# A layer of attention and experts: the b2 terms on ScalarE and GpSimd, another place of b2's transfer, another order of the scores

## What was changed

The shares leave VectorE. ScalarE multiplies b2 of an expert by the weights (four 128x128 activations, `Copy` with a scale for each token), into a ring of 3 tiles, or, for a batch's first expert, into the batch's sum. GpSimd adds the ring's tiles to the sum. VectorE adds the sum to the result once for each batch. b2 is loaded behind group 6. On some sides of the attention's steps the scores for the maxima are made ahead of the transposed scores; counted by the condition, and where both kinds exist, these are side 1 of steps 8, 12, 16, 20, 24, 28 and side 0 of steps 16 and 24.

```diff
-W1_BEHIND, W2_BEHIND, B2_BEHIND = (1, 2), (3, 4, 5, 6), 7
+W1_BEHIND, W2_BEHIND, B2_BEHIND = (1, 2), (3, 4, 5, 6), 6
-SHARES_BEFORE = {7: [(0, 3)]}
-SHARES_AFTER = {2: [(0, 0)], 3: [(0, 1), (0, 2)], 8: [(0, 4)], 9: [(0, 5), (0, 6)], 10: [(0, 7)], 11: [(1, 0), (1, 1)],
-                12: [(1, 2)], 13: [(1, 3), (1, 4)], 14: [(1, 5)], 15: [(1, 6)], 16: [(1, 7)]}
+SHARES_BEHIND = {2: (0, 1, 2), 3: (3, 4, 5), 9: (6, 7), 10: (8, 9), 11: (10, 11), 12: (12, 13), 13: (14,), 14: (15,)}
+SHARE_RING = 3
+SHARE_ADDED = {11: 0, 15: 1}
+def shares_into_ring(i):
+    return i - i // E - 1
...
+            def sum_share(i):
+                b, n = i // E, shares_into_ring(i)
+                pool.wait_ge(share_made, i + 1)
+                if i % E > 1:
+                    pool.wait_ge(share_summed, n)
+                pool.tensor_tensor(b2_sum[b][:, :, :], b2_sum[b][:, :, :], share[:, n % SHARE_RING, :, :], ALU.add)\
+                    .then_inc(share_summed, 1)
...
+            for i in range(B * E):
+                if i % E:
+                    sum_share(i)
...
+            def maxima_first(t, side):
+                return t % QT == 0 and t < STEPS and (side == 1 or t % (2 * QT) == 0 and t >= 4 * QT)
...
                 for side in range(2):
-                    if b_step:
+                    if b_step and not maxima_first(t, side):
                         score_t(w, 2 * side)
                         score_t(w, 2 * side + 1)
...
                         score(t, 2 * side)
                         score(t, 2 * side + 1)
+                    if b_step and maxima_first(t, side):
+                        score_t(w, 2 * side)
+                        score_t(w, 2 * side + 1)
...
+            def make_share(i):
+                b, e, n = i // E, i % E, shares_into_ring(i)
+                act.wait_ge(b2_in, 16)
+                act.wait_ge(weight_ready, b + 1)
+                if e and n >= SHARE_RING:
+                    act.wait_ge(share_summed, n - SHARE_RING + 1)
+                to = share[:, n % SHARE_RING, :, :] if e else b2_sum[b][:, :, :]
+                for q in range(QT):
+                    last = act.activation(to[:, q, :], b2_all[:, e, :], ACT.Copy, scale=weight[b][:, q, e:e + 1])
+                last.then_inc(share_made, 1)
...
                     act.activation(h(m), hidden_bank(m), ACT.Relu, bias=chunk_bias(m)).then_inc(h_ready, 1)
                 if n == 7:
                     exp_logits(1)
+                for i in SHARES_BEHIND.get(n, ()):
+                    make_share(i)
...
-            def add_share(b, e, outputs):
...
+            def add_shares(b, outputs):
+                dve.wait_ge(share_summed, (E - 1) * (b + 1))
                 dve.wait_ge(y_added, outputs)
...
+                dve.tensor_tensor(acc[b][:, :, :], acc[b][:, :, :], b2_sum[b][:, :, :], ALU.add).then_inc(shares_added, 1)
+                dve.wait_ge(shares_added, b + 1)
...
-                for b, e in SHARES_BEFORE.get(n, ()):
-                    add_share(b, e, n - Y_LAG)
                 add_expert(n - Y_LAG)
...
-                for b, e in SHARES_AFTER.get(n, ()):
-                    add_share(b, e, n - Y_LAG + 1)
+                if n in SHARE_ADDED:
+                    add_shares(SHARE_ADDED[n], n - Y_LAG + 1)
```

More of the change, by code:

```diff
@@ L107 @@
 SMALL_AFTER_OUT = {2: "ctx1_1", 3: "attn1", 4: "out1", 6: "x2_1"}
-SHARES_BEFORE = {7: [(0, 3)]}
-SHARES_AFTER = {2: [(0, 0)], 3: [(0, 1), (0, 2)], 8: [(0, 4)], 9: [(0, 5), (0, 6)], 10: [(0, 7)], 11: [(1, 0), (1, 1)],
-                12: [(1, 2)], 13: [(1, 3), (1, 4)], 14: [(1, 5)], 15: [(1, 6)], 16: [(1, 7)]}
-SHARES_BY = [E * (b + 1) for b in range(B)]
+SHARES_BEHIND = {2: (0, 1, 2), 3: (3, 4, 5), 9: (6, 7), 10: (8, 9), 11: (10, 11), 12: (12, 13), 13: (14,), 14: (15,)}
+SHARES = [i for n in SHARES_BEHIND for i in SHARES_BEHIND[n]]
+SHARE_RING = 3
+SHARE_ADDED = {11: 0, 15: 1}
+def shares_into_ring(i):
+    return i - i // E - 1
 SMALL_IN_DRAIN = [n for t in range(STEPS, SLOTS) for n in small_in_slot(t)]
@@ L243, in layer @@
         b2_all = sb("b2_all", [P, E, C])
+        share = sb("share", [P, SHARE_RING, QT, C])
+        b2_sum = [sb(f"b2_sum{b}", [P, QT, C]) for b in range(B)]
         gate_w = sb("gate_w", [P, E])
@@ L264, in layer @@
         w1_in, w2_in, gate_in, b_in = sem("w1_in"), sem("w2_in"), sem("gate_in"), sem("b_in")
-        b2_in, shares_added = sem("b2_in"), sem("shares_added")
+        b2_in, share_made, share_summed, shares_added = sem("b2_in"), sem("share_made"), sem("share_summed"), sem("shares_added")
         small_filled, small_emptied = sem("small_filled"), sem("small_emptied")
@@ L408, in _ @@
                 sp.wait_ge(y_added, E * (b + 1) + (1 if tiles.start else 0))
-                sp.wait_ge(shares_added, SHARES_BY[b])
+                sp.wait_ge(shares_added, b + 1)
                 sp.dma_start(out[b].rearrange("(p q) c -> p q c", q=QT)[:, tiles, :], acc[b][:, tiles, :]).then_inc(stored, 16)
@@ L1134, in add_expert @@
                 last.then_inc(y_added, 1)
-            def add_share(b, e, outputs):
-                dve.wait_ge(b2_in, 16)
-                dve.wait_ge(weight_ready, b + 1)
+            def add_shares(b, outputs):
+                dve.wait_ge(share_summed, (E - 1) * (b + 1))
                 dve.wait_ge(y_added, outputs)
[L1141 to L1145, removed]
+                dve.tensor_tensor(acc[b][:, :, :], acc[b][:, :, :], b2_sum[b][:, :, :], ALU.add).then_inc(shares_added, 1)
+                dve.wait_ge(shares_added, b + 1)
             dve.wait_ge(x_loaded[0], 16)
```

## What the kernel has to compute

```python
x = x + attn_ref(layernorm(x), ...)      # 16 heads of 8, softmax(QK/sqrt(8) + slopes*rel), LoRA on q, k, v, o
x = x + ffn_ref(layernorm(x), ...)
def ffn_ref(x, gate_w, gate_b, w1, b1, w2, b2):       # E = 8 experts, K = 2, C = 128, H = 256
    probs = softmax(xf @ gate_w + gate_b)
    gates, expert_idx = top_k(probs, K)
    h = relu(einsum('nc,ech->neh', xf, w1) + b1)
    expert_out = einsum('neh,ehc->nec', h, w2) + b2
    weights = einsum('nk,nke->ne', gates, onehot)     # 0 for the experts not taken
    out = einsum('ne,nec->nc', weights, expert_out)
```

## The kernel as it stood

| what | before |
|---|---|
| median of the runs, us | 167.25 |
| profiled execution, us | 168.13 |
| its span (slowest core), us | 166.2 |
| spans of the eight cores, us | 163.8 to 166.2 |
| busy: TensorE, VectorE, ScalarE, GpSimd | 95%, 85%, 64%, 21% |
| busy in 54 to 90 us (36 us, attention): TensorE, VectorE, ScalarE | 35.5, 34.5, 32.5 us |
| busy in 140 to 145 us (5 us, experts): TensorE, VectorE, ScalarE, GpSimd | 5.00, 4.59, 2.32, 0 us |
| one add of 128x512 on GpSimd (mean of `X<-x_in,xn`) | 1,274 ns |
| shares on VectorE, 64 instructions | 18.2 us |

### One profiled run, no edit

One profiled execution on the slowest core, in us unless ns is written; L12 is line 12 of the kernel. 1 busy time (PEld: TensorE's weight loads), 2 busy tenths in 40 slices (PEclk: granted clock), 3 DMA queues, 4 the chain that ended last, 5 costly groups with the idle time before them and its releaser, 6 DMA issues.

```text
span 166.2 us, 3330 instructions; the slowest of 8 cores (163.8 to 166.2 us)
## 1 busy us (share of the span) xinstructions
PE 157.8 (95%) x1218; PEld 93.5 (56%) x1218; DVE 142.1 (85%) x336; ACT 106.9 (64%) x203; POOL 34.6 (21%) x54
## 2 busy tenths in 40 slices
PE   6999999999999999999999989999999999999980
PEld 2443455343433443343435324569999989989980
DVE  1786999999999999989989955397799898898884
ACT  3214657999999999998796989643434454345300
POOL 8715356949100881010010100000000000000000
PEclk9978999999999999999999999999999999999997
DMA  3660121603424140223201030000000000010001
GB/s 95 125 125 2 31 64 39 189 2 100 129 73 154 40 126 21 79 67 84 80 20 51 2 122 10 0 4 2 0 4 0 0 0 0 4 65 0 0 4 63
DMA packets 8339, 8.21 MB, mean 49 GB/s; under 512 B 1793, under 2 KB 6337, under 8 KB 8258
## 3 DMA queue, kind: packets, MB, share of 16 engines
q1 hardware_dynamic: 7840, 7.00, 14.9%
q0 software_dynamic: 192, 0.92, 2.3%
q10 hardware_dynamic: 290, 0.07, 0.2%
HBM read 4.58 MB, written 0.52 MB: 31 GB/s over the span
## 4 chain that ended last, share of the span: by engine, by line
PE 79%; DVE 9%; ACT 4%; DMA 4%; issue 2%; SPq 0%; DVEq 0%
PE PS L711 17%; PE PS L865 16%; PE PS L685 14%; PE PS L734 5%; PE PS L736 5%; PE PS L735 5%; PE PS L669 4%; DVE rowmax L1050 3%; PE PS L658 3%; DMA x_in<-in_x 2%; PE PS L569 2%; ACT probs L931 2%; PE PS L638 2%; PE PS L741 2%; PE PS L575 1%
## 5 line engine op out<-in xcount | busy, mean ns | idle before, releaser
L1050 DVE TENSOR_REDUCE rowmax<-PS 128x2 f32<-128x1024 f32 x64 | 74.1, 1218 | 2.1 <-PE PS L669 1.6
L931 ACT ACTIVATE probs<-PS 128x512 f32<-128x512 f32 x128 | 67.5, 599 | 4.1 <-PE PS L685 3.0
L711 PE MATMUL PS<-probs,V 128*32 128x256 f32 (+1 forms) x456 | 39.2, 417 | 0.9 <-ACT full L946 0.7
L685 PE MATMUL PS<-Qst,Kst 32*128 32x512 f32 x128 | 34.3, 495 | 0.8 <-DMA Qst<-nm_lo 0.6
L998 ACT ACTIVATE probs<-PS,b 128x512 f32<-128x512 f32 x28 | 19.2, 688 | 22.1 <-PE PS L736 21.7
L669 PE MATMUL PS<-Kst,Qst 32*128 32x512 f32 x128 | 32.0, 494 | 0.0
L685 PEld LDWEIGHTS PS<-Qst,Kst 32*128 32x128 f32 x128 | 15.5, 181 | 23.3 <-issue 10.8
L865 PEld LDWEIGHTS PS<-w,probs 128*128 128x128 f32 x224 | 26.8, 192 | 1.0
L865 PE MATMUL PS<-w,probs 128*128 128x128 f32 x224 | 27.0, 275 | 0.0
L1142 DVE SCALAR_TENSOR_TENSOR x_in<-b_all,weight,x_in 128x128 f32<-128x128 f32 x64 | 18.2, 347 | 1.5
L1131 DVE SCALAR_TENSOR_TENSOR x_in<-PS,weight,x_in 128x128 f32<-128x128 f32 x56 | 15.8, 344 | 2.8 <-DVE x_in L1142 2.4
(11 more groups left out here) (111 smaller groups left out, 142.4 us busy)
## 6 DMA issues: line engine op xcount, KB each, us to landing
w<-in_w SPq DMA_DIRECT2D x2, 512.0 KB, 4.2
w<-in_w SPq DMA_DIRECT2D x4, 256.0 KB, 3.0
Kst<-whole_hi SPq DMA_DIRECT2D x14, 64.0 KB, 2.1
Qst<-whole_hi SPq DMA_DIRECT2D x14, 64.0 KB, 2.1
x_in<-in_x SPq DMA_DIRECT2D x2, 256.0 KB, 5.4
b_all<-in_b SPq DMA_DIRECT2D x1, 512.0 KB, 4.4
Kst<-whole_lo SPq DMA_DIRECT2D x7, 64.0 KB, 2.1
Qst<-whole_lo SPq DMA_DIRECT2D x7, 64.0 KB, 2.1
```

Source lines behind the costliest of these rows:

```text
L685: pe.matmul(st_bank(J * w + i), Kst[b][rows, g, q * P:(q + 1) * P], Qst[b][rows, g, :], start=True, stop=True).then_inc(st_ready, 1)
L711: last = pe.matmul(ctx_bank[32 * j:32 * j + 32, queries], values[:, at:at + 32], probs[:, w % PROBS_RING, j, queries], start=first, stop=l ...
L931: act.activation(probs[:, w % PROBS_RING, B_HEADS[i], :], st_bank(n), ACT.Exp)\
L1050: dve.reduce_max(rowmax[k % 2][:, 2 * p:2 * p + 2, q], PS[:, 2 * p:2 * p + 2, :], AX_X).then_inc(max_taken, 1)
```

## Timing with the edit

Run time went down by 0.72%.

| what | before | after |
|---|---|---|
| median of 20 runs, us | 167.51 | 166.28 |
| ratio to before, 95% interval | | 0.9928 (0.9911 to 0.9944) |
| profiled execution, us | 168.13 | 166.10 |
| its span, us | 166.2 (core 7) | 164.1 (core 5) |
| busy: TensorE, VectorE, ScalarE, GpSimd | 95%, 85%, 64%, 21% | 96%, 77%, 75%, 32% |

The change is worth 0.7%, about 1.2 us. On the chip of the first four experiments cores 0 to 3 were granted a lower TensorE clock than cores 4 to 7 in nearly every execution of every kernel and took longer, so those kernels are compared by the median span of cores 4 to 7 (of each execution, then over the executions), and three of them have no ratio.

A forecast was written before the change was run, and what follows sets the result against it. In the experts' stage TensorE never pauses and bounds the kernel, with VectorE's tail behind it. Tail -1.3, pause +0.8 and score order -0.4 sum to -0.9 us, so 166.3 us; range 165.0 to 167.8.

The forecast's parts named there:

- VectorE's tail behind the last matmul: End of the experts' stage: shares cost only VectorE's work after TensorE's last matmul; moving them removes 1.3 us.
- The pause before attn1's projection: Six shares behind groups 2 and 3 delay attn1's copy on ScalarE, so TensorE pauses about 0.8 us.
- The price: ScalarE's queue ahead of attn1's copy: 1.25 us for a share, 1.4 us for a group's ReLUs.
- The backlog later: Two shares behind each of groups 9 to 12 put ScalarE nearly 3 us behind, which the hidden tiles' ring bears.
- The order of the scores: Attention stage: maxima waited 1.6 us for scores; the new order saves at most that, taken as 0.4 us.
- b2's transfer: Loading of b2: group 6 is early enough; no gain in time was given.
- the wrong term: Attention stage: the 0.4 us saving credited to the new order of the scores.

The follow-up runs named there:

- the first four experiments: Median spans of cores 4 to 7: change without new score order 163.07 us, old kernel with new order 165.00, change with shares spread 162.60, change unaltered 163.00.

## Review

### Why the prediction was right, and where its terms were not

The forecast was 166.3 us and the time is 166.28 us. The main cause was foreseen, two terms of the sum and a backlog had the wrong size, one gain was foreseen for the wrong reason, and that the two numbers agree so closely is in part luck.

**Main cause: VectorE's tail behind the last matmul.** The prediction said that in the experts' stage TensorE never pauses, so the shares (the b2 terms, one for each expert) on VectorE cost only the stretch in which VectorE still works after TensorE has ended. That held. Without the last two shares (8 of 64 instructions) the old kernel took 0.988 of its time (0.983 to 0.993), and its tail was 0.65 us instead of 2.52; without four shares of the middle (16 of 64) it took 1.001 (0.998 to 1.004), with the tail of 2.52 us. Moving all of them away shortened the tail from 2.52 to 0.78 us. So 16 us of VectorE's work taken off gave 1.73 us.

**The size of that gain was too small.** The prediction took 1.3 us, as it put the add of the summed shares and the last two experts' adds one behind the other at the end. In the trace after, the sum is added from 158.86 to 159.55 us, for the most part in a gap in which VectorE would have waited for the next output. Of its 0.69 us about 0.13 reach the end: the tail is 0.78 us with this add and was 0.64 to 0.66 us in the old kernel without its last two shares, which has no add of a sum. The gain was 1.73 us.

**The pause before attn1's projection was foreseen, and too large.** The prediction said that six shares in ScalarE's queue ahead of the copy of attn1 would hold up TensorE by 0.8 us (its own figures, 121.4 us against a start at 120.52, give 0.9). They hold it up by 0.46 us, 0.36 ahead of the projection and 0.11 behind its start, where it took 1.16 us instead of 1.06. With the shares spread, one behind each of six groups, both were gone, and the median span of four undisturbed cores fell by 0.40 us. The price was off in two places: a share took 1.18 us where the estimate was 1.25 (three of them ran from 111.24 to 114.77 us), and a pair of ReLUs whose input is ready took 1.14 us in the queue, not 1.4. The Trainium skill, "ScalarE: Activation LUTs", section "What ACT_TABLE_LOAD costs", gives an activation with immediates 186 ns plus 0.833 ns for each element, 93 ns more for each pointer operand, and 93 ns of overlap between neighbours; for 128 elements and one pointer these figures make an estimate of 386 ns long and 293 ns apart. The trace agrees: 400 ns on average, and twelve in 3.62 us.

**The backlog later was too large too.** The prediction let ScalarE fall behind by nearly 3 us from group 9 to 12, at no cost. Two shares and two ReLUs took 3.48 us (144.27 to 147.75) against TensorE's period of 3.19, so it grew by 0.3 us a group, and before the last group's ReLUs ScalarE waited for TensorE again (0.30 us at 155.14).

**The order of the scores: this step failed.** The prediction gave 0.4 us to making the scores of the maxima first. Alone, the order measured 1.0008 (0.9945 to 1.0071), and the attention stage kept its 95.7 to 95.9 us on seven of eight cores. The whole change with the old order has the attention stage of the whole change with the new one (95.4 to 95.6 us on seven of eight cores).

**What came in its place was not foreseen: b2's transfer.** The prediction said only that group 6 is early enough. With the transfer's place alone changed the attention stage was 95.51 us instead of 95.83 on average, and shorter on each of the eight cores than on any core of the kernel before: the transfer of the second part of group 7's maxima is issued 0.60 us and not 0.94 us behind the first, and TensorE waits for it for at most 0.17 us and not for 0.52 to 0.67. The timed ratio (0.9991, 0.9966 to 1.0016) is too coarse for 0.3 us, so this term rests on the traces.

Why SyncE issues the second part later in the kernel before is open. Its data is not late: GpSimd has it ready 0.50 us behind the first part's issue in both kernels. That b2's transfer stands behind it is not enough either: behind group 6 the same transfer leaves the two parts 0.60 us apart. One rival was not tested, the loading of instructions. On every core of the kernel before, the DMA queue that the profile calls q14, instruction, moves 8 KB at most 0.32 us ahead of the first part's issue, with nothing for over 40 us before; with b2 behind group 6 it has moved one more 8 KB 3.9 to 5.3 us ahead of it.

**The sum.** -1.73 + 0.46 - 0.35 = -1.62 us in the spans; about +0.2 us outside them, which was seen in all kernels with the shares on ScalarE and whose cause is open; the median moved by -1.2 us (-0.9 to -1.5). The forecast was -0.9 us. Its too small tail and its too large pause err in the same direction and add up, so in the spans it is 0.7 us short. The 0.2 us outside the spans, which it didn't foresee, took back a part; the rest is noise and the starting point, 167.25 us in the prediction and 167.51 us beside the result. And the 0.4 us of the wrong term stood for the 0.35 us of the missing one. These agreements are luck.

### What to carry to other kernels

When an engine is busy for most of a stage but another never waits for it, its work is worth only the part that lies behind the other's last result: move what stands there first, here two of sixteen shares (they were only left out in a run, moving them alone was not tried). Work that is moved into another engine's queue is paid at the next copy that stands behind it; put it in one by one, where that queue waits anyway (here 0.46 us). Look at the queue that issues transfers as one looks at an engine: in which place of its program b2's half megabyte stood went with 0.34 us in the issue of a small transfer that TensorE waits for, though the small one is issued first.

### What the runs showed of the hardware

A VectorE add of two 128x512 tiles in SBUF took 1.34 us where it met GpSimd's adds, and 0.69 us where GpSimd was idle, the same on all eight cores (1.342 to 1.346 and 0.692 to 0.693 us). Timeline of the meeting, core 5, after, VectorE and then GpSimd:

```profile
146.12 1.34 DVE L1182 TENSOR_TENSOR x_in<-x_in,b_sum 128x512 f32<-128x512 f32 x1
...
147.05 1.55 POOL L463 TENSOR_TENSOR b_sum<-b_sum,share 128x512 f32<-128x512 f32 x1
```

GpSimd's add before it ran from 145.63 to 146.91, and VectorE's ended 0.55 us behind that, as if it had done most of its usual 0.69 us only once GpSimd was done; GpSimd's next add took 1.55 us instead of 1.28. The adds of an expert's output, which read one of their two tiles from PSUM, kept their 1.13 us for four beside GpSimd's adds (148.13 to 154.45 us in the same trace). The Trainium skill, "SBUF — State Buffer", section "Who interferes with whom", states that a VectorE instruction with two inputs in SBUF contends with a GpSimd instruction that reads SBUF, and one with a single SBUF input, outside the modes that use two ports, doesn't. By that rule, the trace agrees, with these numbers. Here it cost nothing, as VectorE had time at 146 us and GpSimd had ended (156.21) before the add at 158.86.
